# Gate scores from host-transposed inputs, row statistics in the queue, and one unrolled schedule, in a routed expert kernel

### Which function is being tuned?

```python
# x, ctx: (32, 512, 512) f32; gate_w (8, 512); expert_w (8, 512, 512); mlp_weight (1, 1024)
h = layernorm(x)
x1 = x + (h @ w_dec)[:, :, None] + (ctx @ w_enc)[:, None, :] + bias   # DIM = S = 512
y = layernorm(x1)
chosen = argmax(y @ gate_w.T)                                         # one of 8 experts for each token
out = x1 + y + expert_w[chosen] @ y
```

### What does the change do?

- Host: x and ctx are also handed over transposed (h on the partitions), W transposed, the gates as 32 stationary columns (8 gates, sum, dot, mean), and a payload of token numbers and batch numbers. The gathered rows still come from x as it was.
- Scores: the gates are the stationary operand, 32 columns wide, and x streams past, 256 tokens for each of four output groups at partitions 0, 32, 64, 96. The context dot with `w_enc` is made the same way instead of on VectorE. A step's scores are copied once and transposed twice (128x128) back to tokens.
- The queue's rows are 5 words instead of 2: token, sum of x1, dot, mean, batch. The variance of a row of x is taken after the gather (`square_x` on the gathered rows).
- Identity is added to W, so the residual is x1 itself and `make_base` goes. W needs no transposes on TensorE.
- Loads of x and ctx after the first three half-step buffers are issued from the ACT queue, each after the scoring that frees its buffer.
- All loops are unrolled into one schedule `slot(u)`; a tile is mixed 29 slots and multiplied 35 slots after slot n. `x1` has 12 buffers, `meta` one for each tile. The queue is not filled as a whole any more, only its dummy rows and its ends.

```diff
-            def score(s, j):
-                for c in range(HC):
-                    last = nc.tensor.matmul(ps_sc[:, j, columns], xT[:, j % 2, c * P:(c + 1) * P],
-                                            gates[:, c, columns],
-                                            start=(c == 0), stop=(c == HC - 1))
+            def score(s, c):
...
+                for j in range(4):
+                    last = nc.tensor.matmul(ps_x[ROWS * j:ROWS * (j + 1), 0:BLOCK], gates[:, c, :],
+                                            x_in[:, m % IN_BUFS, c % 2, BLOCK * j:BLOCK * (j + 1)],
+                                            start=(c == 0), stop=(c == HC - 1))
+                last.then_inc(x_scored, 1)
+            def slot(u):      # TensorE
+                t, i = divmod(u, TS)
+                n = u - MULTIPLY
+                if tile_on(n):
+                    e = find_expert(n)
+                if i == 1 and 1 <= t <= NS:
+                    transpose_scores(t - 1)
+                if tile_on(n + 1):
+                    transpose_ln(n + 1)
+                if mix_on(u - MIX):
+                    spread_enc(u - MIX)
...
+                if t < NS:
+                    if i < 4:
+                        score_ctx(t, i)
+                    else:
+                        score(t, i - 4)
...
+                if tile_on(n):
+                    multiply(n, e)
+            def load_x(m):    # ScalarE's queue
+                act.wait_ge(x_scored, 2 * (m - IN_BUFS) + 2)
+                act.dma_start(x_in[:, m % IN_BUFS, :, :], xT[m // 2, m % 2]).then_inc(x_loaded[m % IN_BUFS], 16)
+            def square_x(n):
...
+                nc.scalar.activation(junk[:, :], x_got[:, n % TS, :], ACT.Square, scale=-1.0,
+                                     bias=meta[:, n, 3:4].bitcast(FP32),
+                                     accum_out=x_ss[:, n:n + 1]).then_inc(x_squared, 1)
+            def weights_plus(e):
+                dve.wait_ge(w_in[e % W_BUFS], 16 * (e // W_BUFS + 1))
+                for c in range(HC):
+                    here = w_stage[e % W_BUFS][:, c * (H + P):c * (H + P) + P]
+                    last = tt(here, here, table("ident"), ALU.add)
+                last.then_inc(w_plus, 1)
+            def mix(n):
...
+                if n == 0:
+                    dve.wait_ge(w_lo_set, E)
+                stt(x1[:, n % X1_BUFS, :], x_got[:, n % TS, :], delta[:, n:n + 1], ps_bcast[:, :],
+                    ALU.add, ALU.add).then_inc(x1_set, 1)
+            def finish(n):
...
+                stt(res[:, n % RES_BUFS, :], ps_mm[:, n % 2, :], pick_scale[:, n:n + 1], x1[:, n % X1_BUFS, :],
                     ALU.mult, ALU.add).then_inc(res_set, 1)
```

More of the change, by code:

```diff
@@ L221, in build @@
         loT = sb("loT", [P, 2, HC * P], FP16)
[L222 to L230, removed]
+        w_stage = [x1[:, 4 * k:4 * k + 4, :].rearrange("p c h -> p (c h)") for k in range(3)]
+        w_stage.append(res[:, :, :].rearrange("p c h -> p (c h)"))
+        W_BUFS = len(w_stage)
+        ps_e = pb("ps_e", [P, 512], FP32)
+        ps_x = pb("ps_x", [P, 512], FP32)
         ps_rows = pb("ps_rows", [P, 512], FP32)
@@ L257, in build @@
         w_chain = sem("w_chain")
-        w_T = sem("w_T")
         w_hi_set = sem("w_hi_set")
         w_lo_set = sem("w_lo_set")
[L262 to L269, removed]
+        c_scored = sem("c_scored")
+        x_scored = sem("x_scored")
+        se_copied = sem("se_copied")
+        sx_copied = sem("sx_copied")
+        enc_T = sem("enc_T")
+        tok_T = sem("tok_T")
+        enc = sem("enc")
+        es_set = sem("es_set")
+        enc_split = sem("enc_split")
+        enc_rowed = sem("enc_rowed")
+        tab_set = sem("tab_set")
         route = sem("route")
-        enc_split = sem("enc_split")
-        enc_scored = sem("enc_scored")
-        enc_rowed = sem("enc_rowed")
         ranked = sem("ranked")
-        std1_set = sem("std1_set")
-        queued = sem("queued")
+        queued = [sem(f"queued{k}") for k in range(2)]
+        ends_set = sem("ends_set")
+        ended = sem("ended")
         pool_waited = sem("pool_waited")
@@ L282, in build @@
         scale = sem("scale")
-        meta_in = [sem(f"meta_in{j}") for j in range(TS)]
+        meta_in = [[sem(f"meta_in{k}{j}") for j in range(TS)] for k in range(2)]
         got = [sem(f"got{j}") for j in range(TS)]
-        keep = sem("keep")
-        batch_set = sem("batch_set")
+        x_squared = sem("x_squared")
+        std_x_set = sem("std_x_set")
+        deltas = sem("deltas")
         oh_set = sem("oh_set")
@@ L301, in build, with at, tile_on, mix_on @@
         lo_set = sem("lo_set")
-        base_set = sem("base_set")
         multiplied = sem("multiplied")
         res_set = sem("res_set")
[L305 to L358, removed]
+        stored = [sem(f"stored{k}") for k in range(RES_BUFS)]
+        def at(chain, k, name):
+            return k * len(chain) + chain.index(name) + 1
+        def tile_on(n):
+            return 0 <= n < TILES
+        def mix_on(n):
+            return 0 <= n < NG * TS
+        def half_at(u, offset):
+            k, left = divmod(u - offset, 4)
+            return k if left == 0 and 0 <= k < 2 * NG else None
+        def weights_at(u, offset):
+            return [e for e in range(E) if 13 + (3 * e) // 2 + offset == u]
         block = stack.enter_context(nc.Block())
@@ L456, in _ @@
-            for t in range(5):
-                step(t)
-            with sp.Fori(5, NS - 1) as t:
-                step(t)
-            for t in range(NS - 1, NG + 4):
-                step(t)
-            for k in range(4):
-                sp.wait_ge(stored[k], 16 * ((TILES - k + 3) // 4))
+            def load_weights(e):
+                if e >= W_BUFS:
+                    alone(w_lo_set, e - W_BUFS + 1)
+                sp.dma_start(w_stage[e % W_BUFS], w_T[e]).then_inc(w_in[e % W_BUFS], 16)
@@ new lines, in _, with end_queues @@
+            for e in range(E):
+                load_weights(e)
+            alone(blank_in, 16)
+            for j in range(TS):
+                sp.dma_start(queue[DUMMY + j * P:DUMMY + (j + 1) * P, :], no_rows[:, :]).then_inc(dummy_set, 16)
+            def end_queues():
+                alone(ends_set, 1)
+                rows = [sp.value_load(ends[0:1, e:e + 1], min_val=0, max_val=DUMMY - P) for e in range(E)]
+                for e in range(E):
+                    sp.dma_start(queue[bass.ds(rows[e], P), :], no_rows[:, :]).then_inc(ended, 16)
@@ new lines, in fetch_meta @@
+            def fetch_meta(g):
+                routed = min(g + 1, NS - 1)
+                alone(pick, at(PICK, g, "entry"))
+                rows = [sp.value_load(pick_entry[0:1, g * TS + j:g * TS + j + 1], min_val=0, max_val=ENTRIES - P)
+                        for j in range(TS)]
+                if g == 0:
+                    alone(dummy_set, 16 * TS)
+                for k in range(2):
+                    alone(queued[k], 16 * TS * ((routed - k) // 2 + 1))
+                if routed == NS - 1:
+                    alone(ended, 16 * E)
+                for j in range(TS):
+                    sp.dma_start(meta[:, g * TS + j, :], queue[bass.ds(rows[j], P), :]).then_inc(meta_in[g % 2][j], 16)
@@ L466, in _ @@
+            for g in range(NG):
+                if g == NS - 2:
+                    end_queues()
+                fetch_meta(g)
+            for k in range(RES_BUFS):
+                sp.wait_ge(stored[k], 16 * ((TILES - k + RES_BUFS - 1) // RES_BUFS))
         @block.gpsimd
         def _(pool):
-            nc.gpsimd.memset(x_got[:, :, :].bitcast(I32), NO_TOKEN).then_inc(queue_fill, 1)
-            pool.wait_ge(queue_fill, 1)
+            nc.gpsimd.memset(x_got[:, :, :], 0.0).then_inc(cleared, 1)
@@ L552, in _ @@
-            for t in range(5):
-                step(t)
-            with pool.Fori(5, NS) as t:
-                step(t)
-            for t in range(NS, NG + 4):
-                step(t)
+            enqueues = {4: (0, 1, 2), 5: (3, 4, 5), 6: (6, 7)}
+            def slot(u):
+                t, i = divmod(u, TS)
+                if tile_on(u - SCATTER):
+                    scatter(u - SCATTER)
+                for e in weights_at(u, 1):
+                    widest(e)
+                if mix_on(u - GATHER):
+                    gather(u - GATHER)
+                if 1 <= t <= NS:
+                    for j in enqueues.get(i, ()):
+                        enqueue(t - 1, j)
+                if i == 2 and 1 <= t <= NS:
+                    split_enc(t - 1)
@@ L560, in _ @@
+            for u in range(STEPS * TS):
+                slot(u)
         @block.scalar
@@ L679, in _, with square @@
-            copy_xT(0, 0)
-            for t in range(5):
-                step(t)
-            with act.Fori(5, NS - 1) as t:
-                step(t)
-            for t in range(NS - 1, NG + 4):
-                step(t)
+            def square(n):
+                act.wait_ge(x1_set, n + 1)
```

(248 more changed lines are left out.)

925 lines of the change are left out of this document (322 added, 603 removed).

### Where does the old version spend its time?

One profiled execution on the slowest core, in us unless ns is written; L12 is line 12 of the kernel. 1 busy time (PEld: TensorE's weight loads), 2 busy tenths in 40 slices (PEclk: granted clock), 3 DMA queues, 4 the chain that ended last, 5 costly groups with the idle time before them and its releaser, 6 DMA issues.

```text
span 801.0 us, 20985 instructions
## 1 busy us (share of the span) xinstructions
PE 696.3 (87%) x4340; PEld 475.3 (59%) x4341; DVE 571.6 (71%) x2182; ACT 600.1 (75%) x1198; POOL 433.8 (54%) x507
## 2 busy tenths in 40 slices
PE   6858555799989899899989998999898989599996
PEld 5848545566756666566657665667575745255553
DVE  3646465587968687788867986887687868388862
ACT  4958443789877879698968896988687867488882
POOL 2004244465656555665757575747575657646632
PEclk9877765799999999899999998999899999799998
DMA  8956527184837384756565656665655433334321
GB/s 306 343 173 206 210 67 250 42 273 148 294 104 276 121 271 146 237 183 213 202 215 204 220 206 210 197 223 184 215 204 170 146 106 108 113 108 136 104 76 37
DMA packets 84019, 145.09 MB, mean 181 GB/s; under 512 B 30325, under 2 KB 30325, under 8 KB 83842
## 3 DMA queue, kind: packets, MB, share of 16 engines
q1 hardware_dynamic: 58194, 77.26, 29.2%
q0 software_dynamic: 25776, 67.27, 25.0%
HBM read 111.84 MB, written 36.59 MB: 185 GB/s over the span
## 4 chain that ended last, share of the span: by engine, by line
PE 38%; issue 19%; DMA 17%; DVE 11%; POOL 7%; SPq 4%; DVEq 1%; ACT 1%; POOLq 0%; ACTq 0%
PE ps_mm L812 23%; DMA queue<-payload,entry 10%; POOL queue L488 5%; DMA meta<-queue 5%; PE ps_scores L748 4%; PE ps_lnT L709 4%; SPq L418 3%; PE ps_xT L736 2%; DVE oh L1143 2%; DVE res L1177 2%; DMA x_in<-in_x 2%; PE ps_bcast L726 2%; DVE x L1155 2%; POOL out L503 1%; PE ps_rows L791 1%
## 5 line engine op out<-in xcount | busy, mean ns | idle before, releaser
L496 POOL DMA_INDIRECT x_got<-in_x,meta x136 | 140.8, 1035 | 153.5 <-DMA meta<-queue 106.8
L812 PE MATMUL ps_mm<-w_hi,hiT 128*128 x540 | 212.0, 393 | 0.0
L812 PE MATMUL ps_mm<-w_lo,hiT 128*128 x540 | 211.9, 392 | 0.0
L812 PE MATMUL ps_mm<-w_hi,loT 128*128 x540 | 211.0, 391 | 0.0
L503 POOL DMA_INDIRECT out<-res,ids_out x135 | 135.8, 1006 | 74.7 <-DVE res L1177 35.4
L748 PEld LDWEIGHTS ps_scores<-gates,xT 128*128 128x128 f32 x1024 | 145.9, 211 | 16.4 <-ACT xT L597 4.0
L488 POOL DMA_INDIRECT queue<-payload,entry x128 | 130.5, 1019 | 39.2 <-issue 35.6
L748 PE MATMUL ps_scores<-gates,xT 128*128 128x10 f32 (+1 forms) x1024 | 139.4, 273 | 3.6 <-DVE enc_now L932 2.0
L1177 DVE SCALAR_TENSOR_TENSOR res<-ps_mm,pick_scale,base 128x512 f32<-128x512 f32 x135 | 101.2, 750 | 47.2 <-PE ps_mm L812 40.9
L624 ACT ACTIVATE hiT<-ps_lnT 128x512 f16<-128x512 f32 x135 | 80.3, 595 | 65.7 <-PE ps_lnT L709 64.5
L1155 DVE SCALAR_TENSOR_TENSOR x<-x_got,meta,ps_bcast 128x512 f32<-128x512 f32 x136 | 101.0, 742 | 16.8 <-PE ps_bcast L726 14.0
(11 more groups left out here) (151 smaller groups left out, 829.5 us busy)
## 6 DMA issues: line engine op xcount, KB each, us to landing
x_in<-in_x SPq DMA_DIRECT2D x32, 1024.0 KB, 7.3
c_in<-in_ctx SPq DMA_DIRECT2D x32, 1024.0 KB
x<-in_L_ffn_expert_w SPq DMA_DIRECT2D x4, 1024.0 KB, 13.0
meta<-queue SPq DMA_DIRECT2D x136, 1.0 KB
x_got<-in_x,meta POOLq DMA_INDIRECT x136, 5.0
out<-res,ids_out POOLq DMA_INDIRECT x135
base<-in_L_ffn_expert_w SPq DMA_DIRECT2D x2, 1024.0 KB, 11.5
res<-in_L_ffn_expert_w SPq DMA_DIRECT2D x2, 1024.0 KB, 14.2
```

The lines of the kernel that those rows point to most:

```text
L496: pool.indirect_dma_start(x_got[:, j, :], None, x_rows, bass.IndirectOffsetOnAxis(ap=meta[:, j, 0:1].bitcast(U32), axis=0), bounds_check=N ...
L812: last = nc.tensor.matmul(ps_mm[:, j % 2, :], lhs[:, j % 2, xs], w[:, bass.ds(e, 1), at].rearrange("p a h -> p (a h)"), start=(k == 0), st ...
```

### How long did it take before?

| from the profile | value |
|---|---|
| span of the profiled execution | 801.0 us |
| PE, DVE, ACT, POOL busy | 696.3, 571.6, 600.1, 433.8 us |
| DMA | 145.09 MB, mean 181 GB/s |
| ACT copy of the transposed x (L597) | x128, 597 ns |
| ACT residual base (L632) | x135, 805 ns |
| ACT squares (L616, L606) | 714 and 713 ns each |
| DVE product with the context row (L1185) | x128, 684 ns |
| POOL indirect DMAs (L488, L496, L503) | 1019, 1035, 1006 ns each |

### What was expected?

TensorE was taken to bound the kernel while scores and multiplications run together. The sum was 112 us start, 391 us for 93 tiles, 151 us for 42 tiles and 8 us to end: 662 us; predicted 660, range 605 to 730.

### What happened to the run time?

The edit cost 3.8% of the run time.

| | median us | range | ratio to before (95%) |
|---|---|---|---|
| before | 802.17 | 798.33 to 805.53 (5 runs) | |
| after | 833.89 | 830.38 to 844.19 (5 runs) | 1.0375 (1.0338 to 1.0413) |

The change made the kernel 3.75% slower. The profiled execution, with a span of 842.4 us, was the longest of the five, some 10 us above the median, and the ratio leaves it out; the trace is read for where waits stand, not for the last per cent.

What follows compares the result with a forecast made beforehand.

Steps and rivals of the forecast that it cites:

- TensorE bounds the middle: While scores and multiplications run together: TensorE, busy 94.69 of 100 us, is the limit; ScalarE (83.87) and VectorE don't take its place.
- the 0.4 us assumed: TensorE's scores in a slot: four 256-column matmuls in four column groups, taken at 0.4 us, replacing 1.4 us.
- The slot falls to 4.2 us: One tile's turn in the middle: 5.2 us before, 1.4 us of scores and transposes out, 0.4 us in.
- 391 us: The middle, from first multiplication to last score: 93 tiles at 4.2 us each.
- GpSimd's three DMAs of 1.0 us each stay under it: GpSimd in a middle slot: its three DMAs of 1.0 us fit below the forecast 4.2 us slot.
- The start: Before the first multiplication: 112 us instead of 150, without weight transposes or full queue fill and with better spread waits.
- The tail: After the scores end: 42 tiles at 3.6 us without the base, 151 us; before took 3.9 us a tile.
- The strongest way to slower: Scores on TensorE: groups run one after another, several passes, clock 0.67; slot 6.3 us, total about 860; slower given 0.05.

### Why was the prediction wrong?

Forecast were 660 us, 605 to 730, and a faster kernel; measured were 833.89 us and a slower one.

**The main cause of the slowdown** is that the sum of squares of x moved from rows streamed in long before to rows that are gathered one slot earlier. (A slot is one tile's turn in the schedule that all engines follow.) In the middle a gather took 5.7 us to land (median), up to 8.6, and a slot lasted 5.4. ScalarE stood 188.9 us for these rows over the run. It works in program order, so the normalised tile (`ln`) and its fp16 part (`hiT`), which TensorE needs, came late too, and TensorE stood 100.7 us for `ln`. With the square made independent of the gathered rows the ratio to before fell from 1.0375 to 0.9607, and with all work done and the later steps merely two slots later it fell to 0.9600. The same change with more distance is 4% faster instead of 3.75% slower.

**TensorE bounds the middle: it does before, and did not after.** The forecast took TensorE, busy 94.69 of 100 us before, to stay the limit with less work. Its work fell as forecast. Scores and transposes of x took 1.41 us a slot, and the streamed scores take 0.46 us, near the 0.4 us assumed; the column groups overlap, as 1,024 f32 columns in four groups go in 0.46 us where 512 columns of f32 transposes go in 0.49 us. The Trainium skill, TensorEngine Tiling (Array Packing), section Theoretical Speedup, states up to 4 times for a small dimension of 32 or less; the trace agrees in direction, with at least 2.1 times by these two rows, if a column of an f32 product costs no less than one of an f32 transpose.

**The step that failed** was "The slot falls to 4.2 us", reached by comparing busy times: the engines' sums were weighed against each other, and ScalarE's wait for gathered rows stood in the sum at nothing. From the first multiplication to the last score the profiled execution took 499.8 us (168.1 to 667.9), where 391 us were forecast: 109 us of the miss. The forecast counted 93 tiles there; 92 were multiplied, 5.4 us each. The change showed both slots, 24 for the gather and 25 for the square, and the page of before had the landing time of a gather, 5.0 us against a slot of 4.2, so the wait could have been foreseen.

**"GpSimd's three DMAs of 1.0 us each stay under it" was mis-sized.** They start 1.3 us apart, so three are 3.9 us a slot, and the six small operations that split the context column add 0.3: 4.2 us, as much as the whole forecast slot, before any wait. Once in eight slots GpSimd also stands 4.5 to 5 us until token numbers have been read back from the queue (meta), 0.6 a slot; by this estimate it is filled at about 4.8 us. Even with the later steps two slots later a tile took 4.69 us, not 4.2.

**The start was mis-sized: 112 us forecast, 168.1 measured, 150 before.** Without the wait of the square it was 156.2 us. With nothing changed but the split of the context column, on VectorE instead of GpSimd, it was 141.3: GpSimd no longer stood 7.4 to 8.7 us at each changeover between the all-reduce of the weights and the small tensor operations. The Trainium skill, GPSIMD Engine Reference, section 2.1 Instruction dispatch, states that the first call to a freshly loaded kernel pays about 6 us with no visible instruction in the profile. The trace shows stops without a visible instruction too, longer ones of 7.4 to 8.7 us; that loading is their cause was not tested. The kernel before has such stops as well, so they did not make the kernel slower, but they kept its start from becoming short.

**The tail**, the tiles after the last score, was forecast at 151 us, 42 tiles at 3.6 us, and took 163.7 (667.9 to 831.6, 43 tiles at 3.8). From 640 us on ScalarE still stood 21.5 us for gathered rows; with the later steps two slots later the tail took 3.5 us a tile (586.0 to 745.0 us, 45 tiles), so the forecast size was about right and the same wait was missing from it. The 3.9 us a tile that it started from was read from 620 us on, while the scores of before ran until 644.8; from there its 39 tiles took 3.8 us each.

**The strongest way to slower**, column groups one after another at a low clock, did not happen. The granted clock did fall, from 0.97 to 0.91 between 300 and 400 us, where TensorE was busy 82 us instead of 95; with the later steps two slots later it was 0.97 there again. The probability of 0.94 for faster rested on busy shares alone.

Left open is what sets the 4.7 us a tile once the square has room. Result buffers don't: with 8 instead of 4 a tile took 4.72 us. One more slot for the round trip of the queue left 4.70 and brought TensorE a wait for the transposed one-hot rows; taking the split, 2.2 us in eight slots, from GpSimd gave 0.14 us a tile. With both, the later steps two slots later and the split on VectorE, the kernel took 723.01 us, a ratio of 0.9067, the fastest measured, yet with 4.55 us a tile in the middle and not 4.2.

### What carries over to other kernels?

When a change makes an in-order engine read something that a DMA brings, count the slots between the issue and the reader, and hold them against the landing time before adding up busy times; a reader one slot behind a 5.7 us gather held up ScalarE, and TensorE behind it. When busy work is removed, the slots are meant to get shorter while transfers keep their length (here 4.2 us forecast against 5.7), so distances that were enough must be counted anew. A cheap test is to move the reader, by changing the offsets alone: one line was worth 7.5% here (0.9600 over 1.0375). An engine's cost is the time between starts, not its busy time: three indirect DMAs of 1.0 us filled 3.9 us of GpSimd.

### What did the runs show of the hardware?

In the kernel after, GpSimd stood 7.4 to 8.7 us, with nothing to wait for that the profile shows, at each of the four changes between a partition all-reduce and small casts, copies and subtractions, and not between all-reduce and indirect DMA (0.2 us). In the kernel before such stops lasted 6.0 to 12.5 us. Its indirect DMAs of 1.0 us start 1.3 us apart, even back to back. A gather of 128 rows landed 3.5 to 8.6 us after its issue, 5.7 in the median, with the DMA engines busy 0.64 to 0.67 of the time.
